# A quantised cross-attention block: the last context tile in three pieces, another order of the output products, and LoRA's down projection as columns of the FFN

## The chip, the cores and the metric

The kernel runs on one core of a Trainium2 chip. The metric is the time of one execution on the device, in microseconds, the median of several runs. A core has TensorE (PE) for matrix products, VectorE (DVE), ScalarE (ACT) and GpSimd (POOL) for the rest, and SyncE (SP), which here only issues transfers. Each engine works through its own list of instructions in order and waits on semaphores for the others. SBUF is the working memory, PSUM (eight banks of 128 x 512 fp32) holds matmul results.

## What is computed

x is 2 x 64 x 1024 (B = 2 batches, T = 64 tokens, E = 1024), the context 2 x 1024 x 1024. Three blocks follow each other, each on the layer norm of the running x:

```python
q1 = fake_quant(layernorm(x), x1_scale, x1_zp)     # round(x/s + z) clipped to 0..255, (q - z) * s
q2 = fake_quant(ctx, x2_scale, x2_zp)
x = x + q1 @ q2                                    # per batch

h = layernorm(x)                                   # 32 query heads, 8 key/value heads of 32, causal
q, k, v = rope(h @ Wq.T), rope(h @ Wk.T), h @ Wv.T
x = x + softmax(mask(q @ k.T / sqrt(32))) @ v @ Wo.T

h = layernorm(x)
x = x + h @ (qweight * scales[:, None]).T + bias + (h @ lora_A.T) @ lora_B.T * 2.0
```

## The kernel before

All 128 tokens lie on the 128 partitions; products over 1024 run in KT = 8 tiles of 128.

**Cross product.** The context comes in tiles k of 128 rows for both batches; a unit is one tile of one batch. SP issues seven whole tiles and the last in two halves of 512 columns (L270, L272), then wk, the table of rotations and mask (L274), wq, wv and the LoRA A matrix aTs. When all units are rounded it issues wo in four quarters, the int8 FFN weights, the bias, LoRA B (eight copies, bTs) and the scales (L284 to L292). VectorE rounds each unit to a byte (`quantise`, L521); ScalarE rounds batch 1 of the last tile only (L337). TensorE multiplies (`cross`, L704) into two banks of 512 columns, with `keep_warm` matmuls on constant data in waits (L687). VectorE adds x (L547), with the row sums, and centres (`centre`, L452), the second half of the columns on ScalarE (L321). ScalarE also widens the mask (maskb, L340), which TensorE writes into the score banks first (`open_scores`, L746).

**Attention.** TensorE transposes the centred rows (L737), ScalarE and VectorE copy them into nT, and TensorE projects K, the first half of Q, V and the second half of Q (L743). The eight key heads are worked in two halves a = 0, 1: scores (L770), on VectorE maximum and `shift` (L589), on ScalarE `exponent` (L356), on TensorE `transpose_exp` (L775) and on ScalarE `take_pT` (L361); VectorE sums and inverts (`inverse_sums`, L599) and spreads the inverse to rinvX (L608); TensorE `attend`s (L784) and transposes the inverse (L798), ScalarE copies that, VectorE multiplies into cT (`normalise`, L611). `output(a, j, k0, k1)` (L805) multiplies cT with tiles of wo for piece j of the columns (256, 512, 256). Products of half 0 stand between the steps of half 1. Each row tile of wo is summed on ScalarE (`sum_wo`, L369) into an extra column of wo, so that piece 0 gives the mean of the next norm.

**FFN.** VectorE adds and centres (`x2_centred`, L463), TensorE transposes, ScalarE copies a rounded part n_hi (L406), VectorE the rest n_lo (`split_low`, L471). GpSimd widens the int8 weights to qwf in four instructions (L424) and then splits LoRA B (L426 to L430). VectorE splits LoRA A into aF between the rotation of the first queries and the first shift (L584, L586). `product(n, src, j, k0, k1)` (L901) runs n_hi and n_lo against qwf in OUT_PIECES of 512, 256, 256 columns (L906); `lora_down` (L911) multiplies aF with both into bank 0, ScalarE and VectorE split that into lora, TensorE multiplies with bF (L935). VectorE scales (L659), adds LoRA to base (L674), adds base (L667), and SP stores each piece.

The order of each engine's list is written out by hand, from L828 on for TensorE, L376 for ScalarE, L619 for VectorE.

## Time and profile before

| | us |
|---|---|
| median of 3 runs (93.27 to 95.18) | 93.54 |
| the profiled execution, its own time | 93.13 |
| its span, first to last instruction | 91.3 |
| TensorE busy | 78.0 (85%) |
| VectorE busy | 52.4 (57%) |
| ScalarE busy | 31.9 (35%) |
| GpSimd busy | 24.7 (27%) |
| moved by transfers | 22.83 MB |

All other times below are those of the profiled execution, in us from the start of its span. A busy share is a mean over stages; which engine sets the end at a time is read from the chain, which is followed back from the last instruction to what released it, step by step. A group of instructions in a timeline runs from its first start for the time given. L12 is line 12 of the kernel; SPq is SP's issue of a transfer.

### The profile page before, as it was taken

The page shows a single profiled execution, that of the slowest core. Times are in us where ns is not written, and L with a number is a line of the kernel's source. Part 1 is how long each engine was busy: PE and PEld are TensorE (multiplying, and loading weights), DVE is VectorE, ACT ScalarE, POOL GpSimd, SP SyncE. Part 2 cuts the span into 40 slices and gives each one's busy share as a digit, 9 for nine tenths or more (in the row PEclk, how much of TensorE's full clock was granted, in tenths as well). Part 3 has the DMA queues.
Part 4 walks back from the last instruction along what each step waited for, and adds up shares of the span by engine and source line. Part 5 has one row for each costly group of instructions (what it writes and reads, how often), then busy time and mean ns, then how long its engine had stood idle before and what let it go on. Part 6 is the DMA issues. An engine that isn't in the chain of part 4 may idle for free.

```text
span 91.3 us, 1415 instructions
## 1 busy us (share of the span) xinstructions
PE 78.0 (85%) x560; PEld 46.8 (51%) x560; DVE 52.4 (57%) x112; ACT 31.9 (35%) x59; POOL 24.7 (27%) x16
## 2 busy tenths in 40 slices
PE   0049499997796999999999899999987999999960
PEld 0013244442332884438864453567853647698950
DVE  4498999965657345008419536509753414583970
ACT  2300540000332970001097479595478004340000
POOL 7980089400000000000000004999995000000000
PEclk9999999999999999999999999999999999999997
DMA  1999999999999999999999999500000000000041
GB/s 31 368 386 418 431 431 420 427 427 342 415 411 414 427 420 423 423 390 418 409 423 401 357 353 193 174 27 0 0 4 0 7 0 0 0 0 0 0 169 61
DMA packets 6246, 22.83 MB, mean 250 GB/s; under 512 B 736, under 2 KB 2400, under 8 KB 4576
## 3 DMA queue, kind: packets, MB, share of 16 engines
q1 hardware_dynamic: 5952, 22.68, 64.4%
q10 hardware_dynamic: 288, 0.07, 0.3%
q8 instruction: 4, 0.07, 0.3%
q14 instruction: 2, 0.02, 0.1%
HBM read 22.22 MB, written 0.52 MB: 249 GB/s over the span
## 4 chain that ended last, share of the span: by engine, by line
PE 60%; DMA 21%; SPq 10%; ACT 3%; DVE 2%; issue 1%; DVEq 0%
PE bank L743 22%; DMA cst<-consts_dram 21%; PE bank L813 16%; PE bank L906 9%; SPq L273 5%; SPq L270 3%; PE bank L781 2%; PE bank L770 2%; PE bank L914 2%; PE bank L794 1%; SPq L272 1%; ACT ctxq L363 1%; PE bank L802 1%; PE bank L748 1%; PE bank L823 1%
## 5 line engine op out<-in xcount | busy, mean ns | idle before, releaser
L424 POOL CAST qwf<-raw 128x2048 fp32r<-128x2048 int8 x4 | 7.9, 2012 | 39.1 <-DMA raw<-qwT_dram 39.1
L813 PE MATMUL bank<-raw,turned 128*128 128x512 f32 (+2 forms) x48 | 15.2, 457 | 0.7 <-DVE turned L615 0.7
L743 PE MATMUL bank<-wq,nT 128*128 128x512 f32 x32 | 14.8, 596 | 0.0
L687 PE MATMUL bank<-warmb 128*128 128x512 bf16 x28 | 9.8, 487 | 5.7 <-DVE stats L487 5.7
L521 DVE TENSOR_SCALAR ctxq<-raw,sc,par 128x1024 uint8<-128x1024 f32 (+1 forms) x16 | 13.0, 866 | 2.7 <-DMA raw<-ctx_dram 2.7
L711 PE MATMUL bank<-ctxq,shift_parts 128*64 128x512 f16 x64 | 10.4, 409 | 1.1 <-DVE ctxq L521 1.1
L813 PEld LDWEIGHTS bank<-raw,turned 128*128 128x128 f32 x48 | 8.6, 190 | 4.9 <-issue 2.4
L743 PEld LDWEIGHTS bank<-wq,nT 128*128 128x128 f32 x32 | 5.7, 190 | 4.9 <-issue 4.8
L687 PEld LDWEIGHTS bank<-warmb 128*128 128x128 bf16 x28 | 2.9, 116 | 9.9 <-issue 9.2
L711 PEld LDWEIGHTS bank<-ctxq,shift_parts 128*64 128x64 f16 x64 | 3.4, 116 | 6.1 <-DVE ctxq L521 2.5
L419 POOL TENSOR_SCALAR x0r<-xs,rowsum 128x1024 f32<-128x1024 f32 x1 | 5.1, 5124 | 5.3 <-DVE rowsum L534 5.3
L594 DVE TENSOR_REDUCE rmax<-bank 128x8 f32<-128x512 f32 x4 | 2.7, 687 | 6.4 <-PE bank L770 6.4
L711 PE MATMUL bank<-ctxq,q1T 128*64 128x512 f16 x32 | 6.3, 395 | 0.0
L337 ACT ACTIVATE ctxq<-raw,par,sc 128x512 uint8<-128x512 f32 x2 | 1.6, 818 | 11.3 <-DMA raw<-ctx_dram 11.3
L262 POOL MEMSET ctxq<- 128x2048 f32 x3 | 5.3, 1807 | 0.0
L906 PE MATMUL bank<-qwf,n_hi 128*128 128x256 f32 (+1 forms) x24 | 4.9, 332 | 0.0
L430 POOL TENSOR_TENSOR bF<-bTs,bF 32x1024 fp32r<-32x1024 f32 x2 | 4.8, 2385 | 0.2
L566 DVE TENSOR_TENSOR ctxq<-bank,rot_tab 128x512 f32<-128x512 f32 x2 | 1.4, 692 | 5.8 <-PE bank L743 5.8
L906 PE MATMUL bank<-qwf,n_lo 128*128 128x256 f32 (+1 forms) x24 | 4.3, 322 | 0.0
L373 ACT ACTIVATE q<-raw 128x1024 bf16<-128x1024 f32 x4 | 4.2, 1048 | 0.0
L373 ACT ACTIVATE q1T<-raw 128x1024 bf16<-128x1024 f32 x4 | 4.2, 1048 | 0.0
L406 ACT ACTIVATE n_hi<-bank 128x256 fp32r<-128x256 f32 (+1 forms) x3 | 1.4, 456 | 7.6 <-PE bank L823 7.6
(115 smaller groups left out, 113.6 us busy)
## 6 DMA issues: line engine op xcount, KB each, us to landing
raw<-ctx_dram SPq DMA_DIRECT2D x7, 1024.0 KB, 12.1
wq<-wq_dram SPq DMA_DIRECT2D x4, 1024.0 KB, 19.6
raw<-wo_dram SPq DMA_DIRECT2D x4, 1024.0 KB, 20.5
raw<-ctx_dram SPq DMA_DIRECT2D x2, 512.0 KB, 19.5
wk<-wk_dram SPq DMA_DIRECT2D x1, 1024.0 KB, 23.0
wv<-wv_dram SPq DMA_DIRECT2D x1, 1024.0 KB, 19.8
raw<-qwT_dram SPq DMA_DIRECT2D x1, 1024.0 KB, 19.9
xs<-x_dram SPq DMA_DIRECT2D x1, 512.0 KB, 3.5
```

The lines of the kernel that those rows point to most:

```text
L262: engine.memset(words, HALF_FILL).then_inc(s_fill[c], 1)
L273: sp.dma_start(wk[:, :, :], wk_in).then_inc(s_wk, 16)
L373: nc.scalar.activation(unused[k % 2], wo[:, k, :], ACT.Copy, accum_out=wo_sum[:, k:k + 1]).then_inc(s_ws, 1)
L419: nc.gpsimd.tensor_scalar(x0r[:, :], xs[:, :], rowsum[:, 1:2], 0.0, ALU.add, ALU.add).then_inc(s_x0r, 1)
L424: nc.gpsimd.tensor_copy(qwf[:, h, ks, :], qw8[:, ks, cols]).then_inc(s_qwf, 1)
L430: nc.gpsimd.tensor_tensor(bF[rows, :], bTs[rows, :], bF[rows, :], ALU.subtract).then_inc(s_bF, 1)
L521: nc.vector.tensor_scalar(to[:, cols], src[:, cols], sc[:, 1:2], par[:, Z2:Z2 + 1], ALU.mult, ALU.add).then_inc(s_u8, 1)
L687: nc.tensor.matmul(spare[:, 0:HALF], warmb[:, 0:P], warmb[:, :], start=True, stop=True)
L711: last = nc.tensor.matmul(XP[h][toks, :], lhsT(toks), ctxq[:, at0:at0 + HALF], start=(k == 0 and n == 0), stop=(k == KT - 1 and n == 2))
L743: last = nc.tensor.matmul(dst, nT[:, k, :], weight(k), start=(k == 0), stop=(k == KT - 1))
L813: last = nc.tensor.matmul(WOP[j][:, 0:n], cT[:, k, :], wo_row[:, k, row0:row0 + n], start=(k == 0), stop=(k == KT - 1))
L906: last = nc.tensor.matmul(FFP[j][:, 0:cols], src[:, k, :], qwf[:, h, k, c0:c0 + cols], start=(n == 0 and k == 0), stop=(n == 1 and k == KT ...
```

## The change

The last context tile comes in three pieces of 512, 256, 256 columns into three banks, and the table is issued ahead of wk. ScalarE rounds batch 1 of the last two tiles. Warm-up matmuls are fewer in the front and gone from attention. aTs and bTs are issued behind the second quarter of wo. VectorE sums the first two row tiles of wo, ScalarE the other six; both exponents of a half stand ahead of both `take_pT`. The output products run in another order, each half's tiles 0, 2, 1, 3, and the inverse is transposed before `attend`. LoRA A becomes 32 columns (16 rounded, 16 rest) in front of qwf, multiplied as part of FFN piece 0, whose result ScalarE spreads to four copies (dn4) and TensorE transposes. FFN pieces are 256, 512, 256. GpSimd splits LoRA B first, then LoRA A, then widens three quarters of the weights; ScalarE widens the fourth. The residual is added in two parts.

```diff
-WARM_A, WARM_B, WARM_0, WARM_1, WARM_2, WARM_3 = 9, 3, 2, 6, 2, 4
+WARM_A, WARM_B, WARM_0, WARM_1 = 9, 3, 2, 4
+WIDEN = [(0, slice(0, 4)), (0, slice(4, 8)), (1, slice(0, 4)), (1, slice(4, 8))]
-OUT_PIECES = [(0, HALF), (HALF, HALF // 2), (HALF + HALF // 2, HALF // 2)]
+LAST_PIECES = [slice(0, HALF), slice(HALF, HALF + 2 * P), slice(HALF + 2 * P, E)]
+OUT_PIECES = [(0, HALF // 2), (HALF // 2, HALF), (HALF + HALF // 2, HALF // 2)]
+A_COLS = 2 * LORA_R
...
+        qwa = at("qwa", wq_at, [P, KT, A_COLS + E], F32R)
+        aF, qwf = qwa[:, :, 0:A_COLS], qwa[:, :, A_COLS:A_COLS + E]
...
-            for h, cols in halves():
-                sp.dma_start(raw_v[:, KT - 1, :, cols], ctx_in[KT - 1][:, :, cols]).then_inc(s_ctx[KT - 1 + h], 16)
+            for j, cols in enumerate(LAST_PIECES):
+                sp.dma_start(raw_v[:, KT - 1, :, cols], ctx_in[KT - 1][:, :, cols]).then_inc(s_ctx[KT - 1 + j], 16)
+            sp.dma_start(cst[:, P:C_ALL], consts[:, P:C_ALL]).then_inc(s_tabs, 16)
             sp.dma_start(wk[:, :, :], wk_in).then_inc(s_wk, 16)
-            sp.dma_start(cst[:, P:C_ALL], consts[:, P:C_ALL]).then_inc(s_tabs, 16)
...
             for c in range(4):
                 sp.dma_start(wo[:, 2 * c:2 * c + 2, :], wo_in[c]).then_inc(s_wo[c], 16)
+                if c == 1:
+                    sp.dma_start(aTs[:, :, :], aT.rearrange("p (k n) -> p k n", k=KT)).then_inc(s_aT, 16)
+                    for j in range(P // LORA_R):
+                        sp.dma_start(bTs[j * LORA_R:(j + 1) * LORA_R, :], bT).then_inc(s_bT, 16)
...
+            act.wait_ge(s_ctx[KT - 2], 16)
+            quantise_second(KT - 2, slice(0, E))
+            for j, cols in enumerate(LAST_PIECES):
+                act.wait_ge(s_ctx[KT - 1 + j], 16)
+                quantise_second(KT - 1, cols)
...
-            sum_wo(0)
+            sum_wo(2)
             exponent(0, 0)
+            exponent(0, 1)
             take_pT(0, 0)
-            exponent(0, 1)
             take_pT(0, 1)
-            sum_wo(1)
             take_inverse(0)
-            for k in (2, 3, 4):
+            for k in (3, 4, 5):
                 sum_wo(k)
             take_queries(1)
-            for k in (5, 6):
+            for k in (6, 7):
                 sum_wo(k)
             exponent(1, 0)
+            exponent(1, 1)
             take_pT(1, 0)
-            exponent(1, 1)
             take_pT(1, 1)
-            sum_wo(7)
             take_inverse(1)
             nc.scalar.activation(warm[:, :], warm[:, :], ACT.Sqrt).then_inc(s_warm, 1)
+            act.wait_ge(s_qw, 16)
+            nc.scalar.activation(*wide(WIDEN[3]), ACT.Copy).then_inc(s_qwf, 1)
...
             squares(2)
+            act.wait_ge(s_ff, 1)
+            nc.scalar.activation(dn4.rearrange("p (c n) -> p c n", c=4),
+                                 FFP[0][:, 0:A_COLS].unsqueeze(1).to_broadcast([P, 4, A_COLS]),
+                                 ACT.Copy).then_inc(s_dn, 1)
             deviation(2)
-            act.wait_ge(s_ld, 1)
+            act.wait_ge(s_ldT, 1)
...
-            pool.wait_ge(s_qw, 16)
-            for h, cols in halves():
-                pool.wait_ge(s_q, h + 1)
-                for ks in (slice(0, 4), slice(4, 8)):
-                    nc.gpsimd.tensor_copy(qwf[:, h, ks, :], qw8[:, ks, cols]).then_inc(s_qwf, 1)
             pool.wait_ge(s_bT, 16 * (P // LORA_R))
             nc.gpsimd.tensor_copy(bF[:, :], bTs[:, :]).then_inc(s_bh, 1)
...
+            pool.wait_ge(s_bF, 2)
+            pool.wait_ge(s_rk, 3)
+            pool.wait_ge(s_aT, 16)
+            nc.gpsimd.tensor_copy(aF[:, :, 0:LORA_R], aTs[:, :, :]).then_inc(s_aF, 1)
...
+            pool.wait_ge(s_qw, 16)
+            for piece in WIDEN[:3]:
+                nc.gpsimd.tensor_copy(*wide(piece)).then_inc(s_qwf, 1)
...
-                for b in range(B):
+                for b in range(B if k < KT - 2 else 1):
                     quantise(unit(b, k), slice(0, E))
...
+                if j == 1:
+                    dve.wait_ge(s_x1, 2)
+                    nc.vector.tensor_tensor(psum[:, 0, 0:1], psum[:, 1, 0:1], psum[:, 1, 1:2], ALU.add).then_inc(s_psum, 1)
...
-            dve.wait_ge(s_aT, 16)
...
+            dve.wait_ge(s_wo[0], 16)
+            for k in range(2):
+                nc.vector.tensor_reduce(wo_sum[:, k:k + 1], wo[:, k, :], AX.X, ALU.add).then_inc(s_wsv, 1)
...
             split_low(0)
+            dve.wait_ge(s_bia, 16)
+            residual(2, 0, 6 * P)
+            x2_centred(2)
             split_low(1)
-            x2_centred(2)
             split_low(2)
...
+            residual(3, 6 * P, E)
...
-            for k in range(KT - 1):
+            for k in range(KT - 2):
                 pe.wait_ge(s_u8, B * (k + 1))
-                for h in range(2):
-                    cross(k, h)
-                if k >= KT - 3:
-                    keep_warm(WARM_0, bank[6])
...
+            keep_warm(WARM_0, bank[6])
+            pe.wait_ge(s_u8, B * (KT - 2) + 1)
+            pe.wait_ge(s_u8a, 1)
+            for j in range(len(LAST_PIECES)):
+                cross(KT - 2, j)
+                pe.wait_ge(s_u8, B * (KT - 2) + 2 + j)
+                pe.wait_ge(s_u8a, 2 + j)
+                cross(KT - 1, j)
...
+            transpose_inverse(0)
             pe.wait_ge(s_v2, 2 * B)
             attend(0)
-            transpose_inverse(0)
             queries(1, 6, KT).then_inc(s_q, 1)
...
-            output(0, 1, 0, 3)
+            output(0, 1, 0, 2)
+            output(0, 2, 0, 1)
             pe.wait_ge(s_rk, 3)
             transpose_queries(1)
             for r in range(R):
                 open_scores(r)
-            output(0, 1, 3, 4)
+            output(0, 2, 1, 2)
             pe.wait_ge(s_qT, 2)
             scores(1)
-            output(0, 2, 0, 4)
-            output(0, 0, 0, 1)
+            output(0, 1, 2, 4)
+            output(0, 2, 2, 3)
             transpose_exp(1, 0)
-            output(0, 0, 1, 4)
+            output(0, 2, 3, 4)
             transpose_exp(1, 1)
-            keep_warm(WARM_2, bank[7])
+            output(0, 0, 0, 2)
+            transpose_inverse(1)
             attend(1)
-            transpose_inverse(1)
-            keep_warm(WARM_3, bank[2])
-            pe.wait_ge(s_cT, 4)
+            output(0, 0, 2, 4)
...
             product(0, n_hi, 0, 0, 4)
             transpose_x2(2)
             product(0, n_hi, 0, 4, 6)
+            pe.wait_ge(s_lo, 2)
+            product(1, n_lo, 0, 0, 6)
             pe.wait_ge(s_hi, 3)
             product(0, n_hi, 0, 6, KT)
-            pe.wait_ge(s_aF, 2)
-            lora_down(0, n_hi)
-            pe.wait_ge(s_lo, len(WO_PIECES))
-            lora_down(1, n_lo)
-            product(1, n_lo, 0, 0, KT)
+            pe.wait_ge(s_lo, 3)
+            product(1, n_lo, 0, 6, KT)
+            product(0, n_hi, 1, 0, 2)
+            pe.wait_ge(s_dn, 1)
+            nc.tensor.transpose(LDP[:, 0:P], dn4, ident).then_inc(s_ldT, 1)
+            product(0, n_hi, 1, 2, 6)
...
-            for j in (1, 2):
-                product(0, n_hi, j, 0, KT)
-                product(1, n_lo, j, 0, KT)
+            product(0, n_hi, 1, 6, KT)
+            product(1, n_lo, 1, 0, KT)
+            product(0, n_hi, 2, 0, KT)
+            product(1, n_lo, 2, 0, KT)
```

## Rows read from the trace of the kernel before

**Rows 1.** The page's slices: TensorE's busy tenths and granted clock in 40 slices.

```profile
PE   0049499997796999999999899999987999999960
PEclk9999999999999999999999999999999999999997
```

**Rows 2.** The chain that ended last, in order of time: start, us, what.

```profile
10.32 18.80 DMA cst<-consts_dram
29.14 0.42 ACT maskb L340
...
30.87 10.47 PE bank L743 x32
...
47.53 2.77 PE bank L743 x6
...
51.94 0.66 PE bank L781 x4
...
56.36 2.67 PE bank L813 x6
...
66.48 0.61 ACT ctxq L363
...
68.43 0.61 ACT x0r L367
...
69.13 0.77 DVE turned L615 x2
...
69.94 5.43 PE bank L813 x16
...
77.76 1.09 PE bank L906 x4
...
80.28 1.74 PE bank L914 x16
...
84.39 3.85 PE bank L906 x32
...
88.79 0.42 DVE ctxq L667
```

**Rows 3.** Issued transfers, wk, then wo's first two quarters: size, us to landing.

```profile
wk<-wk_dram SPq DMA_DIRECT2D x1, 1024.0 KB, 23.0
...
raw<-wo_dram SPq DMA_DIRECT2D x1, 1024.0 KB, 18.2
...
raw<-wo_dram SPq DMA_DIRECT2D x1, 1024.0 KB, 20.1
```

**Rows 4.** SP's timeline, the issue of the same three: start, us.

```profile
5.97 4.31 SPq L273 DMA_DIRECT2D wk<-wk_dram  x1
...
26.07 0.56 SPq L287 DMA_DIRECT2D raw<-wo_dram  x1
...
26.67 0.61 SPq L287 DMA_DIRECT2D raw<-wo_dram  x1
```

**Rows 5.** ScalarE's timeline, the last half tile: start, us, then idle before.

```profile
25.16 0.82 ACT L337 ACTIVATE ctxq<-raw,par,sc 128x512 uint8<-128x512 f32 x1 [0.47 <-DMA raw<-ctx_dram]
```

**Rows 6.** VectorE's timeline: centring, a sum, rinvX of both halves, the residual.

```profile
28.52 0.62 DVE L460 TENSOR_SCALAR nrm<-x,mean 128x256 f32<-128x256 f32 x2
...
50.22 0.68 DVE L602 TENSOR_REDUCE rsum<-ctxq 128x8 f32<-128x512 f32 x1
...
52.93 0.43 DVE L608 COPY rinvX<-rinv 128x512 f32<-128x512 f32 x1
...
66.78 0.84 DVE L608 COPY rinvX<-rinv 128x512 f32<-128x512 f32 x1
...
79.87 1.27 DVE L644 SCALAR_TENSOR_TENSOR turned<-nrm,mean,raw 128x1024 f32<-128x1024 f32 x1
```

**Rows 7.** GpSimd's timeline, the two subtractions of the LoRA B split.

```profile
64.98 2.35 POOL L430 TENSOR_TENSOR bF<-bTs,bF 32x1024 fp32r<-32x1024 f32 x1
...
67.41 2.42 POOL L430 TENSOR_TENSOR bF<-bTs,bF 32x1024 fp32r<-32x1024 f32 x1
```

More of the change, by code:

```diff
@@ L135, in build @@
         qw8 = late[:, 0:2 * E].bitcast(I8).rearrange("p (k n) -> p k n", k=KT)
-        qwf = at("qwf", wq_at, [P, 2, KT, HALF], F32R)
-        n_hi, n_lo, aF = (at(name, raw_at + 4 * (late_at + (2 + j) * E), [P, KT, P], F32R)
-                          for j, name in enumerate(("n_hi", "n_lo", "aF")))
+        qwa = at("qwa", wq_at, [P, KT, A_COLS + E], F32R)
+        aF, qwf = qwa[:, :, 0:A_COLS], qwa[:, :, A_COLS:A_COLS + E]
+        n_hi, n_lo = (at(name, raw_at + 4 * (late_at + (2 + j) * E), [P, KT, P], F32R)
+                      for j, name in enumerate(("n_hi", "n_lo")))
+        dn4 = late[:, 4 * E:4 * E + P]
         bF = at("bF", turned_at + 12 * E, [P, E], F32R)
@@ L176, in build @@
         s_tabs = sem("rotary_and_mask_loaded")
-        s_ctx = [sem(f"ctx{c}_loaded") for c in range(KT + 1)]
+        s_ctx = [sem(f"ctx{c}_loaded") for c in range(KT - 1 + len(LAST_PIECES))]
         s_wq = [sem(f"wq{c}_loaded") for c in range(4)]
@@ L255, in halves, with ffn_out, wide @@
             return [(h, slice(h * HALF, (h + 1) * HALF)) for h in range(2)]
+        def ffn_out(j):
+            at0 = A_COLS if j == 0 else 0
+            return FFP[j][:, at0:at0 + OUT_PIECES[j][1]]
+        def wide(piece):
+            h, ks = piece
+            cols = slice(h * HALF, (h + 1) * HALF)
+            return qwf[:, ks, cols], qw8[:, ks, cols]
         def fill(engine, c):
@@ L665, in final, with add_lora @@
                 dve.wait_ge(s_t, j + 1)
-                dve.wait_ge(s_xl, 2)
+                dve.wait_ge(s_xl, 1 if at0 + n <= HALF else 2)
                 nc.vector.tensor_tensor(outs[:, cols], outs[:, cols], base[:, cols], ALU.add).then_inc(s_fin, 1)
-            dve.wait_ge(s_scl, 16)
-            scaled(0)
-            dve.wait_ge(s_x2b, 1)
-            for h, cols in halves():
+            def add_lora(h):
+                cols = slice(h * HALF, (h + 1) * HALF)
+                dve.wait_ge(s_x2b, h + 1)
                 dve.wait_ge(s_lu, h + 1)
@@ L709, in cross @@
                         toks = slice(b * T, (b + 1) * T)
-                        at0 = unit(b, k) * E + h * HALF
-                        last = nc.tensor.matmul(XP[h][toks, :], lhsT(toks), ctxq[:, at0:at0 + HALF],
+                        at0 = unit(b, k) * E
+                        last = nc.tensor.matmul(XP[j][toks, 0:c1 - c0], lhsT(toks), ctxq[:, at0 + c0:at0 + c1],
                                                 start=(k == 0 and n == 0), stop=(k == KT - 1 and n == 2))
@@ L809, in output @@
                 if j == 0:
-                    pe.wait_ge(s_ws, 4 * a + 4)
+                    pe.wait_ge(s_wsv, 2)
+                    pe.wait_ge(s_ws, 4 * a + 2)
                     row0, n = row0 - 1, n + 1
-                for k in range(4 * a + k0, 4 * a + k1):
+                for i in range(k0, k1):
+                    k = 4 * a + (0, 2, 1, 3)[i]
+                    if a == 1 and j == 0 and i in (0, 2):
+                        pe.wait_ge(s_cT, 3 + i // 2)
                     last = nc.tensor.matmul(WOP[j][:, 0:n], cT[:, k, :], wo_row[:, k, row0:row0 + n],
@@ L903, in product @@
                 at0, cols = OUT_PIECES[j]
-                h, c0 = divmod(at0, HALF)
+                first = at0 if j == 0 else at0 + A_COLS
+                width = cols + A_COLS if j == 0 else cols
                 for k in range(k0, k1):
-                    last = nc.tensor.matmul(FFP[j][:, 0:cols], src[:, k, :], qwf[:, h, k, c0:c0 + cols],
+                    last = nc.tensor.matmul(FFP[j][:, 0:width], src[:, k, :], qwa[:, k, first:first + width],
                                             start=(n == 0 and k == 0), stop=(n == 1 and k == KT - 1))
-                if n == 1:
+                if n == 1 and k1 == KT:
                     last.then_inc(s_ff, 1)
-            def lora_down(n, src):
-                for k in range(KT):
-                    last = nc.tensor.matmul(LDP[:, 0:P], aF[:, k, :], src[:, k, :],
-                                            start=(n == 0 and k == 0), stop=(n == 1 and k == KT - 1))
-                if n == 1:
-                    last.then_inc(s_ld, 1)
             pe.wait_ge(s_qwf, 4)
+            pe.wait_ge(s_aF, 2)
             pe.wait_ge(s_hi, 2)
```

74 lines of the change are left out of this document (36 added, 38 removed).

## Prediction

> **What bounds the kernel now.** I read the slices first, then the chain that ended last in order of time, then the transfers, then each engine's own timeline. In the slices TensorE is busy nearly throughout after the first tenth, at the high clock level all the way [rows 1]. In the chain the start is a transfer: the rotary and mask table lands at 29.11 (10.32 + 18.80), ScalarE widens it into maskb until 29.56, TensorE's open_scores and transposes follow, and the K projection starts at 30.87. From there the chain is TensorE almost to the end, save two places in the second half of attention where ScalarE and VectorE carry it: 0.61 at 66.48, and 0.61 + 0.77 from 68.43 to 69.90. Output's second half starts at 69.94, the FFN at 77.76, TensorE ends at 88.24, VectorE adds until 89.21, and the store takes the span to 91.3 [rows 2]. So three things can shorten it: an earlier K projection, work in place of those two holes, and fewer columns in the FFN. Transfers, read as issue plus time to landing: wk lands at 5.97 + 23.0 = 28.97, wo's first quarter at 26.07 + 18.2 = 44.27 and its second at 26.67 + 20.1 = 46.77, so 2.5 us per 1024 KB [rows 3, 4].
>
> I make the sum against the profiled execution: 93.13 us, span 91.3, 1.83 around it. The median of the runs, 93.54, lies 0.4 above it.
>
> **The front.** ScalarE now rounds batch 1 of tile 6 and all of batch 1 of tile 7. Before, the last half landed by 25.16 and its 512 columns took 0.82 [rows 5]. The extra 1024 columns lie between 0.82 and 1.64; I take 1.25. They run while the first piece of tile 7 is still arriving. Three pieces issue one transfer more, with rows of 1 KB in the last two. No row shows such rows here: the cost is from nothing to a doubling of that half's 0.64 (a quarter of 2.5), and I take 0.2, since the bytes are the same. The last piece is then rounded at about 25.9, the product ends near 26.7 (before 27.3), the third sum of x1 near 27.7, and the centring starts at 27.95 instead of 28.52 [rows 6]. The extra addition of the first two sums, a 128x1 operation, delays the last piece by some 0.2, in that number. The table now stands ahead of wk on SP's queue, so maskb is ready by some 26.5 and leaves the path; transposes and the copies into nT end at about 29.1. wk, pushed back by the table's 64 KB (0.15) and the pieces' 0.2, lands at 29.3. What ends last is wk: K starts at 29.5, **1.37 earlier**. Bounds: 29.0 (nT alone) and 30.87 (no gain). The two warm-up matmuls less behind each of two places cost nothing, since TensorE waits there.
>
> **First half of attention.** K to scores stays back to back, so scores end at 46.15 instead of 47.53. VectorE loses the two widenings of LoRA A and gains two sums of wo rows, behind a new wait for wo's first quarter. A 512-column sum takes 0.68, the nearest 1024-column row 1.27 [rows 6]; each lies between 0.68 and 1.36 and I take 1.2. With wo at 44.4 (0.15 less of aTs ahead of it, the pieces' 0.2 more) they end at 46.85. Behind them queue the maxima and shifts; these start 0.7 after the scores. exponent(0,0) then ends at 48.95, and TensorE, with 2.77 of queries to do [rows 2], gets there at 48.92: no loss, but no cover left either. ScalarE has a new wait too: sum_wo(2) stands before exponent(0,0) and needs wo's second quarter, at about 46.9; it ends at 48.05, when the shift is done. exponent(0,1) no longer stands behind take_pT(0,0), a copy like the 0.61 at 66.48: its transposes start 50.35, 1.6 earlier than 51.94, so this gives 0.2.
>
> Next is rinvX, due at 51.7. The LoRA B split on GpSimd moves here, because bTs is now issued behind wo's second quarter and lands around 48.3. Before, the split stood beside the second rinvX: the copy took 0.84 there and 0.43 in the first half, and it ended 0.29 after GpSimd's first subtraction ended at 67.33 (64.98 + 2.35) [rows 6, 7]. So the copy waits for the GpSimd instruction that is running. Now a copy of bTs (no row here prices it; between nothing and the 2.4 of a subtraction, I take 1.0) and the two subtractions of 2.4 run from about 48.4 to 54.3, the first of them to about 51.9; so the copy waits 0.45 more, and the bounds are 0 and 2.4. The transposed inverse stands ahead of attend on TensorE now, so attend waits with it. The gain is 1.37 + 0.2 + 0.3 (the inverse's transposes fill the wait for pT) - 0.45 = **1.4 at the end of the queries**, 54.95 instead of 56.36.
> The Trainium skill (SBUF — State Buffer, Who interferes with whom) says that a VectorE copy in a two-port mode and a GpSimd instruction exclude each other for a whole instruction. By that rule the trace agrees (the copy went on once 67.33 was past), and the wait here would lie anywhere up to one subtraction.
>
> **Second half of attention.** The output products of half 0 are the same matmuls in another order. The two holes are 0.61 and 0.61 + 0.77 plus their semaphores, 2.2 in all; two pairs of output matmuls now stand in them, in place of the six warm-ups. What is left is a wait at the transposes of exponent(1,1): VectorE's second shift ends 2.7 after the scores (47.53 to 50.22 in the first half [rows 2, 6]) and the exponent 0.6 later, while TensorE has two 512-column products of 0.89 (2.67 / 3, two records to a product [rows 2]), two of half that and a set of transposes, some 3.0; with semaphores I take 0.4. Normalise's result is waited for by halves. Gain 2.2 - 0.4 = **1.8**. ScalarE sums six rows of wo now, not eight, before take_queries and exponent(1,0); wo's last half, 1.4 later behind 576 KB of aTs and bTs, lands by 54, when the sums that want it start. Bounds 1.0 and 2.2.
>
> **FFN.** lora_down's sixteen matmuls, 1.74 on the chain, go. In return sixteen products have 32 columns more: at 3.85 / 32 = 0.12 for 256 columns [rows 2] that is 0.24; one transpose is a sixteenth of 1.74, 0.11. The residual split puts 768 columns (three quarters of 1.27, 1.0 [rows 6]) between split_low(0) and x2_centred(2) on VectorE, in the wait for output's last piece; low parts are due when TensorE wants them, within 0.15. lora is ready some 0.1 late, which is within that. Sum 1.74 - 0.24 - 0.11 - 0.15 = **1.24**, bounds 0.6 and 1.4. Widening: GpSimd starts after the rotated queries, at 57.2, and even at 2.4 each its three pieces end by 66, before the FFN at 74; ScalarE's piece runs between the last inverse and the first n_hi, where it waits anyway. The tail (0.97 of VectorE, 2.09 of store) stays, as its last piece is still 256 columns.
>
> **Sum.** 1.4 + 1.8 + 1.24 = 4.44; 93.13 - 4.44 = **88.7 us**, a span of 86.9.
>
> **Rivals.**
> (a) The copy rinvX(0) meets the second GpSimd subtraction, because bTs lands earlier or exponent(0,1) ends later by half a microsecond. It then waits up to 2.4 instead of 0.45, on the path: 88.7 + 1.95 = 90.6. For it: the wait of the copy for the subtraction [rows 6, 7]; against: only a narrow phase gives it in full.
> (b) wo or wk lands a microsecond or more later than taken, or both: VectorE's and ScalarE's new waits hold exponent(0,0), where no cover is left, and K starts near 30.5. 1.0 to 1.5 is lost: 89.9. For it: transfers follow each other at 2.5 per 1024 KB without a gap; against: the bytes in front hardly change.
> (c) All goes by the lower bounds: wk does not bind (0.5) and the copy meets no GpSimd instruction (0.45): 87.7.
> (d) Slower. Fewer warm-ups in the front let the granted clock fall to 1.2 GHz where the projections start, and each microsecond of matmuls then costs one more. It must hold for 4.4 us of matmuls before all the gain is gone and for 6.3 before the kernel is 2% slower; over the 10.47 of projections [rows 2] it gives 99.2. Against it: the clock stayed at the high level through the slices with holes of the same kind [rows 1].
> (e) The reordering only moves holes: the second half of attention and the FFN give 0.5 together instead of 3.04: 91.2.
>
> **Chances.** Forecast 0.62, (a) 0.13, (b) 0.12, (c) 0.07, (d) 0.02, (e) 0.04. A measurement of this kernel can tell about 2% (1.9 us) from no change. Of the forecast and (a) to (c), 0.92 lies below 91.7; half of (e) and the upper ends of (a) and (b) are within 2%, (d) beyond: faster 0.92, same 0.06, slower 0.02. The range reaches from 87.2, (c) and half a microsecond for the run to run difference, to 90.6, which takes in (a) and (b).
>
> **What would show it.** K's first matmul at 29.5 with a wait on wk or nT; the first sum of wo on VectorE starting when wo lands near 44.4; rinvX(0) longer than 0.43 beside GpSimd's subtraction; output's second half at 66.7; no warm-up behind the scores; the FFN 9.2 long instead of 10.5. It is wrong if TensorE shows idle time over 1 us between 47 and 67, or a granted clock below 1.

## The result and the profile after

The changed kernel takes 90.35 us (median of 4 runs, 89.76 to 90.75) against 93.41 for the kernel before beside it: a ratio of 0.967, interval 0.960 to 0.974. The forecast was 88.7 with a range of 87.2 to 90.6. So the direction held and the time lies in the range, 1.65 above the forecast and 0.25 below the range's upper end. The profiled execution is the longest of the four: 90.75, span 89.0. The forecast was summed up from profiled executions, and against this one it is 2.05 too low.

The slices of the kernel after (TensorE's busy tenths, its granted clock, and what the transfers moved in GB/s):

```profile
PE   0039279696579999999999499999989999999950
...
PEclk9999999999999999999999999999999999999999
...
GB/s 24 331 392 432 427 438 416 427 427 389 321 429 427 438 409 416 416 403 414 413 255 182 313 407 364 377 297 33 0 0 7 0 0 0 0 0 0 51 71 113
```

The clock stays high throughout, so no time went there. Slices are counted from 0. Against [rows 1] the dip in the second half of attention is gone (slice 30), but there is a new one in the first half: slice 22 is 4 tenths, and just ahead of it the transfers fall from 413 to 255 and 182 GB/s. The chain that ended last (start, us, what) says what stands there:

```profile
5.98 20.40 DMA raw<-ctx_dram
26.40 0.61 ACT ctxq L355
...
27.69 21.83 DMA raw<-wo_dram
49.54 1.15 ACT q L397 x2
50.69 0.53 ACT ctxq L382
51.27 0.66 PE bank L827 x4
...
57.03 2.15 PE bank L863 x6
...
76.55 0.68 PE bank L957 x4
...
81.68 4.18 PE bank L957 x26
```

Before, the chain was TensorE from 30.87 on, save the two holes in the second half of attention [rows 2]. Now it runs through two transfers instead: the last piece of context, then wo's second quarter, for which ScalarE's first sum of wo rows (L397) waits until 49.54. The exponent (L382) and TensorE's transposes (L827) queue behind that sum. The places where the engines stood (VectorE's rounding of tile 6 and of the first piece of tile 7, then TensorE's and ScalarE's timelines; in brackets the idle time before, and its releaser):

```profile
23.66 0.81 DVE L555 TENSOR_SCALAR ctxq<-raw,sc,par 128x1024 uint8<-128x1024 f32 x1 [2.30 <-DMA raw<-ctx_dram]
24.88 0.55 DVE L555 TENSOR_SCALAR ctxq<-raw,sc,par 128x512 uint8<-128x512 f32 x1 [0.40 <-DMA raw<-ctx_dram]
...
25.11 0.62 PE L755 MATMUL bank<-ctxq,shift_parts 128*64 128x512 f16 x4 [1.66 <-ACT ctxq L355]
...
30.31 1.53 PE L789 MATMUL bank<-wk,nT 128*128 128x256 f32 x6
...
49.54 1.06 ACT L397 ACTIVATE q<-raw 128x1024 bf16<-128x1024 f32 x1 [2.09 <-DMA raw<-wo_dram]
...
51.27 0.66 PE L827 MATMUL bank<-cst,ctxq 128*128 128x128 f32 x4 [1.44 <-ACT ctxq L382]
```

The K projection in TensorE's timeline of the kernel before:

```profile
30.78 0.89 PE L743 MATMUL bank<-wk,nT 128*128 128x256 f32 x3
```

In that timeline K starts at 30.78; the 30.87 of [rows 2] is the chain's time for it, which begins where the work before it ends. K's start is compared here timeline with timeline. Read by stages: K starts at 30.31, 0.47 earlier instead of 1.37; the queries end at 57.03, later than the 56.36 of before and 2.08 later than forecast; from there to the FFN it is 19.52 instead of 21.40 (57.03 to 76.55, against 56.36 to 77.76 in [rows 2]), a gain of 1.88 (forecast 1.8); the FFN takes 9.31 (76.55 to 85.86) instead of 10.48, a gain of 1.17 (forecast 1.24). What is missing lies wholly ahead of the queries' end, in two places: 0.9 before K, 1.2 between K and the queries' end.

### The profile page after: what moved, and what is told of

Same layout as the page of the kernel before. It is cut to its first block, busy times and chain, and to the rows that moved or that the text cites. A ratio compares the mean times of both kernels' runs of the same rounds, so it can differ in the third digit from the quotient of the medians.

```text
span 89.0 us, 1471 instructions
## 1 busy us (share of the span) xinstructions
PE 72.7 (82%) x583; PEld 46.2 (52%) x583; DVE 53.4 (60%) x116; ACT 33.2 (37%) x59; POOL 23.4 (26%) x17
## 4 chain that ended last, share of the span: by engine, by line
DMA 47%; PE 35%; SPq 6%; DVE 4%; ACT 3%; issue 1%
DMA raw<-wo_dram 25%; DMA raw<-ctx_dram 23%; PE bank L863 13%; PE bank L957 9%; PE bank L789 4%; SPq L287 4%; PE bank L827 2%; DVE ctxq L629 2%; DVE rmax L627 1%; SPq L289 1%; PE bank L840 1%; ACT ctxq L382 1%; ACT q L397 1%; PE bank L848 1%; PE bank L816 1%
## 5 line engine op out<-in xcount | busy, mean ns | idle before, releaser
L555 DVE TENSOR_SCALAR ctxq<-raw,sc,par 128x1024 uint8<-128x1024 f32 (+2 forms) x16 | 12.6, 831 | 4.0 <-DMA raw<-ctx_dram 4.0
L755 PE MATMUL bank<-ctxq,shift_parts 128*64 128x256 f16 (+1 forms) x96 | 10.5, 311 | 3.6 <-ACT ctxq L355 1.7
L730 PE MATMUL bank<-warmb 128*128 128x512 bf16 x18 | 6.0, 476 | 5.9 <-DVE stats L521 5.9
L755 PEld LDWEIGHTS bank<-ctxq,shift_parts 128*64 128x64 f16 x96 | 5.0, 109 | 7.2 <-DVE ctxq L555 4.7
L755 PE MATMUL bank<-ctxq,q1T 128*64 128x256 f16 (+1 forms) x48 | 7.6, 308 | 0.0
L355 ACT ACTIVATE ctxq<-raw,par,sc 128x256 uint8<-128x256 f32 (+2 forms) x4 | 3.1, 816 | 11.1 <-DMA raw<-ctx_dram 11.1
L463 POOL CAST qwa<-raw 128x2048 fp32r<-128x2048 int8 x3 | 5.6, 1900 | 0.0
L957 PE MATMUL bank<-qwa,n_hi 128*128 128x288 f32 (+2 forms) x24 | 5.2, 333 | 0.0
L957 PE MATMUL bank<-qwa,n_lo 128*128 128x288 f32 (+2 forms) x24 | 4.6, 326 | 0.0
L957 PEld LDWEIGHTS bank<-qwa,n_hi 128*128 128x128 f32 x24 | 3.7, 191 | 0.5 <-issue 0.3
L397 ACT ACTIVATE q<-raw 128x1024 bf16<-128x1024 f32 x3 | 3.1, 1050 | 2.1 <-DMA raw<-wo_dram 2.1
## 6 DMA issues: line engine op xcount, KB each, us to landing
wk<-wk_dram SPq DMA_DIRECT2D x1, 1024.0 KB, 14.4
```

What stands on the lines that cost most here:

```text
L397: nc.scalar.activation(unused[k % 2], wo[:, k, :], ACT.Copy, accum_out=wo_sum[:, k:k + 1]).then_inc(s_ws, 1)
L463: nc.gpsimd.tensor_copy(*wide(piece)).then_inc(s_qwf, 1)
L555: nc.vector.tensor_scalar(to[:, cols], src[:, cols], sc[:, 1:2], par[:, Z2:Z2 + 1], ALU.mult, ALU.add).then_inc(s_u8, 1)
L730: nc.tensor.matmul(spare[:, 0:HALF], warmb[:, 0:P], warmb[:, :], start=True, stop=True)
L755: last = nc.tensor.matmul(XP[j][toks, 0:c1 - c0], lhsT(toks), ctxq[:, at0 + c0:at0 + c1], start=(k == 0 and n == 0), stop=(k == KT - 1 and ...
L957: last = nc.tensor.matmul(FFP[j][:, 0:width], src[:, k, :], qwa[:, k, first:first + width], start=(n == 0 and k == 0), stop=(n == 1 and k ...
```

## The experiments

Each kernel is compared with the kernel before on the same chip; where two kernels are set side by side, by their ratios. The first four expectations use the names T1, T1b, T2 and T3 for theories of the loss in the first half of attention, the later ones F, R and X for the front, C for the copy rinvX and T for the front's K start in the kernel with all three edits; each expectation says what its theory is.

### The changed kernel again

> The changed kernel once more, beside the others on one chip. Both theories below: 90.4 us, ratio to before 0.967; wo's second quarter lands near 49.5, TensorE idle 1.4 before the transposes of exponent(0,0). Whether context tile 6 lands at 23.7 again (before 22.25) tells if the late front belongs to the kernel or varies from run to run.

Measured: 90.42 us, ratio 0.966 (0.960 to 0.972). Its profile (span 88.4) shows the same places at other sizes: K starts at 30.50, ScalarE's sum waits until wo's second quarter is there at 48.96, and TensorE stands for 0.67 instead of 1.44 in front of the transposes. So the wait in the first half is there each time, and its size differs between executions by the landing of that transfer. Tile 6 is late again too: VectorE rounds it from 23.84.

### LoRA B issued behind all of wo

```diff
-                if c == 1:
+                if c == 3:
                     sp.dma_start(aTs[:, :, :], ...)
                     for j in range(P // LORA_R):
                         sp.dma_start(bTs[...], bT)
```

> aTs and the eight bTs copies issued behind the last quarter of wo, all else as changed. Theory T1 (the eight 16-row transfers slow wo's second quarter, and sum_wo(2) on ScalarE, waiting for it ahead of exponent(0,0), stops TensorE): wo's second quarter lands near 47.0, the 1.4 idle before the transposes goes, 88.7 us, ratio 0.950. Rival T2 (the quarter is late because the whole front is late and wo is issued 1 us later): it still lands at 49 or later, 90.3 us, 0.967.

Measured: 89.56, ratio 0.957 (0.951 to 0.964). wo's second quarter lands at 47.0 (issued at 27.7, 19.3 to landing) instead of 49.5, ScalarE's sum starts at 47.50 without a wait, and TensorE's transposes follow at 49.69 without one. The queries end at 55.42. A smaller wait came later: 0.27 for the second rotation on VectorE, 0.93 long where it is 0.69 elsewhere, beside GpSimd's subtractions, which now run from 57.30.

### ScalarE's sum behind the exponents

```diff
-            sum_wo(2)
             exponent(0, 0)
 ...
-            for k in (3, 4, 5):
+            for k in (2, 3, 4):
                 sum_wo(k)
             take_queries(1)
-            for k in (6, 7):
+            for k in (5, 6):
 ...
             take_pT(1, 1)
+            sum_wo(7)
```

> Transfers as changed; on ScalarE the first sum of wo moves from ahead of exponent(0,0) to behind the first copy of the inverse, the last sum behind the second take_pT. T1 and T2: the quarter still lands at 49.5 but nothing waits for it ahead of the exponents, 88.7 us, ratio 0.950. Rival T3 (VectorE's two wo sums, which push the first shift behind the scores, are what stops TensorE): 90.3 us, 0.967, with TensorE idle 1.4 as before.

Measured: 89.71, ratio 0.958 (0.953 to 0.964). The wait at the transposes is gone (they start at 49.76), though the transfer is as late as ever. In its place stands a smaller one, on VectorE's copy rinvX (TensorE's timeline, then VectorE's):

```profile
52.92 0.66 PE L848 MATMUL bank<-cst,rinvX 128*128 128x128 f32 x4 [0.40 <-DVE rinvX L641]
```
```profile
51.63 1.23 DVE L641 COPY rinvX<-rinv 128x512 f32<-128x512 f32 x1
```

GpSimd's copy of LoRA B had begun at 51.55 and takes 1.04; rinvX, asked for at 51.63, took 1.23 and ended at 52.86, behind it.

### LoRA B as one transfer of 128 rows

```diff
-                    for j in range(P // LORA_R):
-                        sp.dma_start(bTs[j * LORA_R:(j + 1) * LORA_R, :], bT).then_inc(s_bT, 16)
+                    sp.dma_start(bTs[:, :], bT).then_inc(s_bT, 16)
 ...
-        "bT": rows("L0_ffn_lora_B").T,
+        "bT": _np.tile(rows("L0_ffn_lora_B").T, (P // LORA_R, 1)),
```

> bTs as one transfer of 128 rows (the eight copies stand side by side in its source), at the same place behind wo's second quarter; the same 512 KB. T1 in the form that the 16-row shape is slow, not the bytes: wo's second quarter lands near 47.2, bTs by 48.7, everything behind it some 4 us earlier; 88.7 us, ratio 0.950. If the bytes in front are what costs (T1b) or the late front (T2): the quarter at 48.5 or later, 89.8 to 90.3 us.

Measured: 89.33, ratio 0.955 (0.949 to 0.961). The same 512 KB stand at the same place in the queue. The windows over the stretch in question (stretch, length, busy us of TensorE, its weight loads, VectorE, ScalarE and GpSimd with their counts, granted clock, DMA share, GB/s), of the changed kernel and then of this one:

```profile
45.00:47.00 2.00, 2.00 (x69) 1.15 (x68) 1.89 (x2) 1.91 (x5) 0.00 (x0) 1.00 1.12 205
47.00:49.00 2.00, 2.00 (x8) 1.04 (x6) 1.87 (x3) 0.45 (x1) 0.00 (x0) 1.00 1.02 201
```
```profile
45.00:47.00 2.00, 2.00 (x70) 1.22 (x68) 1.80 (x2) 1.78 (x4) 0.00 (x0) 1.00 1.03 408
47.00:49.00 2.00, 2.00 (x19) 0.98 (x10) 1.73 (x3) 1.95 (x5) 0.44 (x1) 1.00 1.03 420
```

The DMA share is full in both, the bytes are half. With one transfer ScalarE's sum starts at 47.62 without a wait, and LoRA B is there at 48.56 instead of 51.7. What the first four runs settle: eight transfers of 16 rows each run at about half the rate, and they slow wo's second quarter, although it was issued ahead of them; ScalarE's order (sum first) then exposes it on the path. Merging or moving them takes the delay away, and reordering ScalarE takes the wait for it away. That is T1's mechanism at a smaller size, 0.7 to 1.1 us; what T1b, T2 and T3 expected did not come.

The low rate could have been read ahead of the change, in the trace of the kernel before, where the eight transfers stand near the queue's end (issued from 47.77 on, 6.6 to 7.8 to landing). The window there, in the same columns:

```profile
56.00:58.00 2.00, 2.00 (x5) 0.87 (x5) 1.70 (x5) 2.00 (x5) 1.98 (x2) 1.00 0.97 221
```

The Trainium skill (SBUF — State Buffer, Door 1: The DMA port swizzle) says that a transfer into 16 partitions reaches only 4 of the 16 ports, with a limit of about 109 of 436 GB/s (104 measured there). The direction agrees with 205 and 201 against 408 and 420 GB/s here, where other transfers run between the eight; no run here separates ports from row counts, or the rows of a transfer from the number of transfers.

### Tile 7 in two halves again

For the front the suspicion came from the list of DMA queues, cut to half a microsecond (packets, MB, share of 16 engines). The changed kernel at 21.5 to 22:

```profile
q8 instruction: 1, 0.02, 13.7%
```

One packet of kind instruction, 0.02 MB (the page has four of them at 0.07 MB together, so some 17 KB each), takes 13.7% of 16 engines over 0.5 us, that is 1.1 us of one engine. Before, such a packet fell at 25.0 to 25.5, when the context had all but landed (25.16):

```profile
q8 instruction: 1, 0.02, 12.9%
```

Context tile 6, in flight at 21.5, lands at 23.7 now and landed at 22.3 before.

```diff
-LAST_PIECES = [slice(0, HALF), slice(HALF, HALF + 2 * P), slice(HALF + 2 * P, E)]
+LAST_PIECES = [slice(0, HALF), slice(HALF, E)]
 ...
-                if j == 1:
-                    dve.wait_ge(s_x1, 2)
-                    nc.vector.tensor_tensor(psum[:, 0, 0:1], psum[:, 1, 0:1], psum[:, 1, 1:2], ALU.add).then_inc(s_psum, 1)
-            centre(1, x1, 3)
+            centre(1, x1, 2)
```

> The changed kernel with ctx's last k tile in two halves of 512 columns again: two loads, two roundings on each engine, 12 matmuls per k tile instead of 18, no extra addition ahead of the mean. Theory F: the program's instructions are fetched by a DMA of their own (one packet of about 1.0 us on one of the 16 DMA engines), at the moment TensorE reaches a point of its program; 18 matmuls per tile move that moment from 25.0-25.5 us (before) to 21.5-22.0 (after), and the engine that carries it holds up context tile 6. Then here the packet is back at 25 or later, tile 6 lands at 22.2 to 22.4 instead of 23.7, tile 7 whole by 25.2, K's first matmul starts at 29.4 to 29.8 and the time is 89.5 to 89.9 (0.5 to 0.9 under the changed kernel). Theory R (the smaller rows of the pieces' loads slow the queue): tile 6 at 22.3 here too, the packet plays no part. Theory X (the table's load, with 512-byte rows and now ahead of wk, holds tile 6): tile 6 still at 23.7 and K at 30.3, 90.4.

Measured: 91.25, ratio 0.979 (0.976 to 0.982), slower than the changed kernel's 0.967. The front did as F says: the packet falls at 28.0 to 28.5, tile 6 and the K projection are early. VectorE's rounding of tile 6 and TensorE's K:

```profile
22.31 0.81 DVE L554 TENSOR_SCALAR ctxq<-raw,sc,par 128x1024 uint8<-128x1024 f32 x1 [0.96 <-DMA raw<-ctx_dram]
```
```profile
29.41 2.40 PE L785 MATMUL bank<-wk,nT 128*128 128x256 f32 x10
```

K starts 0.9 earlier than in the changed kernel, and still the queries end later, at 57.38. VectorE's, GpSimd's and TensorE's timelines show what took it:

```profile
51.67 2.48 DVE L637 COPY rinvX<-rinv 128x512 f32<-128x512 f32 x1
```
```profile
51.54 4.83 POOL L453 TENSOR_TENSOR bF<-bTs,bF 32x1024 fp32r<-32x1024 f32 x2
```
```profile
54.22 0.66 PE L844 MATMUL bank<-cst,rinvX 128*128 128x128 f32 x4 [1.30 <-DVE rinvX L637]
```

GpSimd's subtraction began 0.13 ahead of the copy, and the copy took 2.48 instead of 0.43. This is the loss that the forecast's rival (a) priced, but at the first of the two subtractions, from its start, where (a) had the second. The wait for wo is still there too (1.17 at the first transposes).

### Pieces in the transfer, halves on TensorE

```diff
+LOAD_PIECES = [slice(0, HALF), slice(HALF, HALF + 2 * P), slice(HALF + 2 * P, E)]
 ...   # on the kernel with two halves: loads and roundings by LOAD_PIECES
-                pe.wait_ge(s_u8, B * (KT - 2) + 2 + j)
-                pe.wait_ge(s_u8a, 2 + j)
+                pe.wait_ge(s_u8, B * (KT - 2) + 2 + 2 * j)
+                pe.wait_ge(s_u8a, 2 + 2 * j)
```

> The kernel of the run with two halves, but the last k tile is still loaded and rounded in 512, 256 and 256 columns; TensorE takes it in two halves, the second after both small pieces, so its 12 matmuls per tile stay. It separates F from R. Theory F: the packet of instructions at 25 or later, tile 6 at 22.2 to 22.4, the last piece landed by 25.2, K's first matmul at 29.4 to 29.8, 89.4 to 89.9. Theory R: tile 6 at 23.7 and the last piece at 26.4 as in the changed kernel, K at 30.3, 90.4.

Measured: 91.55, ratio 0.983 (0.977 to 0.988). VectorE's roundings of tile 6 and of the last piece:

```profile
22.35 0.82 DVE L555 TENSOR_SCALAR ctxq<-raw,sc,par 128x1024 uint8<-128x1024 f32 x1 [0.95 <-DMA raw<-ctx_dram]
...
25.40 0.41 DVE L555 TENSOR_SCALAR ctxq<-raw,sc,par 128x256 uint8<-128x256 f32 x1 [0.36 <-DMA raw<-ctx_dram]
```

Tile 6 is on time and the last piece lands 1.0 earlier than in the changed kernel (26.40), with the very same transfers; against the two halves (25.12) it costs 0.28. K starts at 29.48. The packet falls at 29.5 to 30 here. So the small rows are not what delayed the front: R is out, F stands. The time is that of the two halves, for the same reason: the copy, asked for at 52.11, takes 2.48.

What the packet delays is not always tile 6. The run with ScalarE's sum behind the exponents has the changed kernel's front and its packet at 21.5 to 22, and there tile 6 came on time and the first piece of tile 7 was late (VectorE's rounding of both):

```profile
22.50 0.82 DVE L555 TENSOR_SCALAR ctxq<-raw,sc,par 128x1024 uint8<-128x1024 f32 x1 [0.97 <-DMA raw<-ctx_dram]
...
24.97 0.55 DVE L555 TENSOR_SCALAR ctxq<-raw,sc,par 128x512 uint8<-128x512 f32 x1 [1.66 <-DMA raw<-ctx_dram]
```

With the packet late that piece is rounded from 23.87. The last piece came as late as in the changed kernel (26.49), and K started at 30.41. So K's start hangs on the 1.0 to 1.1 by which all that follows the packet is late, and tile 6 is only where it showed in most runs.

### The table ahead of wk, alone

```diff
+            sp.dma_start(cst[:, P:C_ALL], consts[:, P:C_ALL]).then_inc(s_tabs, 16)
             sp.dma_start(wk[:, :, :], wk_in).then_inc(s_wk, 16)
-            sp.dma_start(cst[:, P:C_ALL], consts[:, P:C_ALL]).then_inc(s_tabs, 16)
```

> The kernel before with one edit: the load of the small table (mask) is put ahead of wk's. Both theories: the mask's cast leaves the path (ScalarE no longer waits for the table ahead of the mean), K's first matmul at 30.2 to 30.5 instead of 30.8, time 0.3 to 0.6 under the kernel before. Theory X says further that tile 6 lands at 23.7 here; F says 22.2 to 22.4 with the packet of instructions still at 25.0 to 25.5.

Measured on the kernel before with this edit: 92.84, ratio 0.996 (0.993 to 0.999). Tile 6 is rounded from 22.25, so the table does not hold it up: X is out. K starts at 29.88, 0.9 earlier than the 30.78 of before and more than expected. Only some 0.6 of it reaches the FFN, which starts at 77.13 in place of 77.76: the second rinvX, which began beside GpSimd's subtraction, grew from 0.84 [rows 6] to

```profile
65.95 1.11 DVE L608 COPY rinvX<-rinv 128x512 f32<-128x512 f32 x1
```

### More matmuls ahead of the same transfers

```diff
             keep_warm(WARM_A, bank[7])
+            for _ in range(24):
+                nc.tensor.matmul(bank[7][:, 0:8], warmb[:, 0:P], warmb[:, 0:8], start=True, stop=True)
```

> The kernel before with one edit: 24 more matmuls of 8 columns in the warming stretch ahead of the transposes of q1 (nobody reads what they write; no load is changed). It moves TensorE to the same point of its program with fewer k tiles done. Theory F: the packet of instructions at 20 to 22.5 instead of 25.0 to 25.5, and the tile in flight then (5 or 6) lands 0.8 to 1.4 us later than in the kernel before, tile 7 whole near 26 instead of 25.1; the time 0 to 0.8 over the kernel before (wk, which set K's start there, may land earlier and give some back). Theories R and X: tile 6 stays at 22.2 to 22.4 and the time at that of the kernel before.

Measured on the kernel before with this edit: 96.02, ratio 1.029 (1.019 to 1.038). The packet of instructions moved to 21.5 to 22, and the tile in flight came late, with no transfer changed. The packet's line, VectorE's rounding of tile 6, TensorE's wait for it, and the windows behind it:

```profile
q8 instruction: 1, 0.02, 13.7%
```
```profile
23.79 2.00 DVE L521 TENSOR_SCALAR ctxq<-raw,sc,par 128x1024 uint8<-128x1024 f32 x3 [2.52 <-DMA raw<-ctx_dram]
```
```profile
25.38 0.62 PE L713 MATMUL bank<-ctxq,shift_parts 128*64 128x512 f16 x4 [2.04 <-DVE ctxq L521]
```
```profile
24.00:26.00 2.00, 0.62 (x6) 0.37 (x8) 1.78 (x3) 0.82 (x1) 0.00 (x0) 0.99 1.05 436
26.00:28.00 2.00, 2.00 (x11) 0.49 (x6) 0.55 (x1) 0.82 (x1) 0.00 (x0) 0.50 1.03 416
```

Tile 6 lands near 23.8 instead of 22.3, as F says from the other side. The time lies 1.8 above the upper end of what F expected, in part because of something that none of the theories held: TensorE stood for 2.04 us waiting for the tile, and then the granted clock was 0.50 (the lower level, 1.2 GHz) from 26 to 28 and 0.66 from 28 to 30; four matmuls of 512 columns took 1.06 instead of 0.62. K starts at 33.00, 2.2 later than before. It is the fall of the clock that the forecast's rival (d) feared, ahead of the projections and brought about by a hole. The clock is worth some 0.9 of the 1.8: the one execution whose mean granted clock was 1.000 took 95.09, the three others, at 0.98, 95.95 to 96.39. Another 0.5 came behind the queries, where the last step of VectorE's second rotation took 1.54 instead of 0.69, beside GpSimd's widening.

### GpSimd's subtractions behind the copy

```diff
             pool.wait_ge(s_bh, 1)
+            pool.wait_ge(s_rX, 1)      # on the kernel with two halves
             for q in (1, 3):
```

> The kernel of the run with two halves with one more wait: GpSimd starts its two subtractions of LoRA B only when the copy rinvX(0) is done. Theory C: that run lost at the copy what it had won in the front, since the copy (51.67, 2.48 us) stood behind a subtraction that had begun at 51.54. Then here the copy takes 0.43, attend starts 2.05 earlier, the queries end at 55.4 to 55.6 instead of 57.4, and the time is 89.0 to 89.5, under the changed kernel. Rival: the copy was slow for another reason (the wo transfers, the K projection's earlier start), it keeps 1 us or more, and the time stays at 91.

Measured: 89.85, ratio 0.965 (0.960 to 0.969), against 0.979 without the wait. VectorE's and GpSimd's timelines:

```profile
51.82 0.43 DVE L638 COPY rinvX<-rinv 128x512 f32<-128x512 f32 x1
```
```profile
52.40 4.79 POOL L454 TENSOR_TENSOR bF<-bTs,bF 32x1024 fp32r<-32x1024 f32 x2 [0.80 <-DVE rinvX L638]
```

The copy takes 0.43 again: C is right and its rival out. The gain fell short of the expected 2.05, since of the copy's extra time only the 1.30 in which TensorE stood was on the path; the queries end at 56.00, 1.38 earlier. The wait for wo (1.38 here) is the rest.

### The three together

```diff
 # on the changed kernel: LAST_PIECES of two halves and LoRA B as one transfer, as above, and
...
             pool.wait_ge(s_bh, 1)
+            pool.wait_ge(s_rX, 1)
```

> Three edits on the changed kernel: tile 7 in two halves (the front's packet of instructions late again), LoRA B as one transfer of 128 rows, GpSimd's subtractions behind rinvX(0). If front (T: K starts at 29.4), wo's second quarter (on time near 46.5) and the copy (0.43) are the three places where the forecast's 1.4 in the front and first half went, the queries end near 54.5 and the time is 88.0 to 88.6, the forecast 88.7. What would be left of a wait is VectorE's sums of wo, which end at 46.4 while the scores end at 45.3: 0.4. Rival: the gains overlap or another wait takes their place (GpSimd's later subtractions beside VectorE's rotation), and it stays at 89.3, that of the one transfer alone.

Measured: 88.45 (88.22 to 88.54), ratio 0.949 (0.945 to 0.953), the fastest kernel here. The chain in order of time:

```profile
29.64 10.42 PE bank L785 x32
...
52.65 1.93 PE bank L785 x4
...
74.17 0.67 PE bank L953 x4
...
79.27 4.21 PE bank L953 x26
```

The chain is TensorE from 29.64 to the queries' end again, 1.23 earlier than the 30.87 of [rows 2]; the queries end at 54.58 (forecast 54.95), the FFN starts at 74.17 and ends at 83.48. With the three causes taken out, the forecast's sum is there: 88.45 against 88.7. One of the three edits also takes away the 0.45 that the forecast charged for the copy; without that term it would have been 88.25.

### The second half's order undone

```diff
             exponent(1, 0)
+            take_pT(1, 0)
             exponent(1, 1)
-            take_pT(1, 0)
             take_pT(1, 1)
...
-            output(0, 1, 0, 2)
-            output(0, 2, 0, 1)
+            output(0, 1, 0, 3)
...
-            output(0, 2, 1, 2)
+            output(0, 1, 3, 4)
...
-            output(0, 1, 2, 4)
-            output(0, 2, 2, 3)
+            output(0, 2, 0, 4)
+            output(0, 0, 0, 1)
             transpose_exp(1, 0)
-            output(0, 2, 3, 4)
+            output(0, 0, 1, 4)
             transpose_exp(1, 1)
-            output(0, 0, 0, 2)
+            keep_warm(2, bank[7])
+            attend(1)
             transpose_inverse(1)
-            attend(1)
-            output(0, 0, 2, 4)
+            keep_warm(4, bank[2])
+            pe.wait_ge(s_cT, 4)
```

> The changed kernel with the order of the second half of attention as it was before: TensorE does output's products of half 0 all ahead of the second set of exponent transposes, ScalarE copies the first transposes ahead of the second exponent, the inverse's transposes stand behind attend, and the six warming matmuls are back. By the forecast's step for the second half this gives back 1.4 to 2.0 us: the two holes of 0.6 and 1.4 open again, from the queries' end to output's second half 13.2 to 13.6 instead of 11.7, and the time is 91.8 to 92.4. Rival: the holes were only moved, the half stays within 0.5 of 11.7, and the time is 90.3 to 90.9.

Measured: 91.99, ratio 0.988 (0.983 to 0.993). The chain in order of time:

```profile
56.89 2.58 PE bank L863 x6
...
66.92 0.61 ACT ctxq L387
...
68.86 0.61 ACT x0r L391
69.56 0.77 DVE turned L648 x2
70.37 5.43 PE bank L863 x16
...
78.19 0.67 PE bank L957 x4
```

The two holes of [rows 2] are back, one ScalarE copy of 0.61 and one of 0.61 with VectorE's 0.77. From the queries' end to the FFN it is 21.30 instead of the changed kernel's 19.52: 1.78 given back; in the time it is 1.6 (91.99 against 90.35 and 90.42), or 2.0 by the ratios. The holes were filled, not moved.

## Why the prediction was right in direction and range, and 1.65 us too low

One of the signs that the forecast gave for being wrong did come: TensorE stood for 1.44 between 47 and 67. The second half of attention and the FFN went as it said, and the time stayed in the range because the range took in rivals (a) and (b): a loss near (b)'s came, though only one of (b)'s two transfers was late.

**The front (forecast 1.37, came 0.47).** The step that failed is "I take 0.2, since the bytes are the same". As to the transfers it was right: pieces instead of halves cost 0.28. What it left out is that three pieces for every k tile make 18 matmuls where there were 12, and that a packet of instructions, which moves with TensorE's program, goes through the same DMA engines as the context. It came some 3.5 us earlier, at 21.5 instead of 25.0, while the context was still arriving; in the profiled execution tile 6 came 1.4 later for it than before, and the last piece 1.0 later than with the packet late. With 12 matmuls per tile K started at 29.41 and 29.48, where the forecast had 29.5. The reason given for 29.5 was wrong, though: "what ends last is wk" (29.3), but in the kernel with two halves wk lands at 27.8 (issued at 10.26, 17.5 to landing), and K waits for the centring at 28.0 (forecast 27.95) and the transposes behind it. In the changed kernel wk lands at 29.05 (14.65 and 14.4 to landing), earlier than forecast, and K waits for the centring at 28.90 and its transposes. So K came near the 30.5 of rival (b), but not for (b)'s reason.

**First half of attention (forecast +0.05, came -1.14).** It took 26.72 from K to the queries' end (30.31 to 57.03) instead of 25.58 (30.78 to 56.36). VectorE's two sums went as forecast: they start at 44.55, when wo's first quarter is there (44.4), and take 2.35 together (2.4). The step that failed is ScalarE's: wo's second quarter "at about 46.9" came at 49.5. The forecast put the 576 KB of aTs and bTs behind that quarter and charged them only to wo's last half. The runs show that the eight transfers of 16 rows slow the one issued ahead of them: merged or moved, they leave ScalarE's sum without a wait. The sentence "no loss, but no cover left either" then did its work: the lateness reached TensorE as 0.67 to 1.44. This is rival (b) in one of its two transfers, with a mechanism that (b) did not have.

**rinvX (forecast 0.45 lost, came 0).** In the changed kernel the copy took 0.43. It began at 52.84, in the same hundredth as GpSimd's first subtraction, and there GpSimd was the slower one:

```profile
52.84 5.08 POOL L453 TENSOR_TENSOR bF<-bTs,bF 32x1024 fp32r<-32x1024 f32 x2
```

The two subtractions took 5.08 instead of the 2.35 + 2.42 and a gap of [rows 7]. The forecast had LoRA B at 48.3, and it came at 51.7, so the copy met the start of the first subtraction instead of its end; that it lost nothing was luck. Where LoRA B came as forecast, as one transfer at 48.56, the copy took 0.63, 0.20 more. The mechanism was right, and its size hangs on which of the two begins first and how far along the other is: 0.43 in the changed kernel, 1.23 and 2.48 where GpSimd began 0.08 and 0.13 ahead, with its copy and with its first subtraction. The forecast took one value, near the low end, where several outcomes were possible. Had the front come on time by itself, the loss of rival (a) would have come with it, as the kernels with the early front show: 91.25 and 91.55.

The Trainium skill (SBUF — State Buffer, SBUF: two separate sides) says that the shared port pair is held by whichever of such a copy and a GpSimd instruction starts first, for the whole instruction. The trace agrees: 2.48 us behind a subtraction that began 0.13 earlier, 0.43 where GpSimd's two took 5.08 instead of 4.84.

**Second half and FFN (forecast 1.8 and 1.24, came 1.88 and 1.17).** Both held by their own steps. The wait left at the transposes of the second exponent is 0.23 (65.21, for ScalarE), where the forecast took 0.4. The undone order gives 1.78 back with the same two holes. The FFN's term rests on the profile alone: 9.31 against 10.48; no run undid it.

**What holds for the whole.** In the profiled executions the span fell by 2.3 (91.3 to 89.0): 0.47 in the front, -1.14 to the queries' end, 1.88 and 1.17 behind, -0.08 at the end (TensorE's last matmul to the end of the span, 3.14 instead of 3.06). The front and the first half are short of the forecast by 0.9 and 1.2, and together they are the miss. The kernel without them takes 88.45.

## What to carry to other kernels

When a change adds instructions to an engine whose program is long, look in the list of DMA queues where its instruction packets fall, and which transfer on the path is in flight then. A new wait with no cover left has to be priced by the slowest transfer near it in the queue, behind it too: count rows and transfers, not bytes alone, and read the rate of such a transfer in the trace before. Where a copy on VectorE and a GpSimd instruction can meet, order them by a semaphore instead of pricing a mean: the one wait was worth 1.4 us here.

## What the runs showed of the hardware that was not expected

- Packets of kind instruction, some 17 KB each, go through the same DMA engines as the data; one takes about 1.1 us of one engine, and the context that followed landed 1.0 to 1.4 later (tile 6 at 23.7 instead of 22.3; in one run tile 6 on time and the next piece at 25.0 instead of 23.9). The packet moves with TensorE's matmuls: it fell at 27.0 to 29.5 in the four kernels with two halves and 12 per tile, at 21.5 with 18, and 24 small ones added to the kernel before moved it from 25.0 to 21.5. That last run is why it is put down to TensorE's program; no row names the engine it is for. That one DMA engine's lag holds the whole transfer is an inference from its size and time; no row shows that engine by itself.
- Eight transfers of 64 KB into 16 rows each left 205 and 201 GB/s where one of 512 KB left 408 and 420 (221 in the kernel before), and delayed a transfer issued before them by 2.5 us (49.5 instead of 47.0).
- In one run TensorE's granted clock fell to 0.50, its lower level, from 26 to 28, behind a wait of 2.04 us; it had been busy 0.62 of the 2 us from 24 to 26. A tile 1.5 late then became 2.2 at K's start. In the changed kernel, behind a wait of 1.66, the clock stayed high.
